# Graph network with two norms: where the first norm, the x0 copies, the degree sums, the bounds' words and the last group stand

## The chip, the core and the metric

The kernel runs on one core of one Trainium2 chip. The metric is the device time of one execution in microseconds (us), median of three runs. TensorE is PE in the rows, VectorE DVE, ScalarE ACT, GpSimd POOL; SP is the queue that issues the DMAs.

## What is computed

```python
# 3125 nodes of 256 features, 50000 edges sorted by dst; dst is denser at low numbers
x = _layernorm(x + _L0_gnn_ref(x, src, dst, edge_weight, L0_gnn_W, L0_gnn_b), axis=-1)
x = _layernorm(x + _L1_gnn_ref(x, edge_index, L1_gnn_W), axis=-1)
...
# _L0_gnn_ref: one weighted sum over edges
msgs = edge_val[:, None] * X[edge_col]
h = jax.ops.segment_sum(msgs, edge_row, num_segments=N_NODES)
return h @ W.T + b
...
# _L1_gnn_ref: gcn_layer five times, x0 is always the first norm's output, relu after each
agg = jax.ops.segment_sum(x[src], dst, num_segments=x.shape[0])
agg = agg / jnp.maximum(deg, 1.0)[:, None]
h = ALPHA * x0 + (1.0 - ALPHA) * agg
return h @ W
```

## The kernel before

Nodes are kept as NB = 25 blocks of 128. All of the graph is turned into dense 128-node blocks of counts (`adj`, fp16, kept in SBUF) and of weights (`wadj`), and every sum over edges is then a matmul. All engines run programs of their own, in an order written out by hand, and meet at semaphores.

**Window stage** (0 to about 728 us). Destinations are cut into windows of 16 nodes, eight to a block (WPB = 8), 196 in all. For a window `all_steps` runs one step, and further ones in a loop whose two bounds come from a table in SBUF, `bounds`, two 16-bit values to a word. In a step POOL subtracts the window's number (`scal`), DVE makes one-hot rows (`lo_rows`, `key_rows`), ACT weighs them, and PE multiplies them into PSUM (lines 1009 to 1015). ACT copies the window (569, 572), DVE adds its low part (768). At the start of each block every engine reads the block's bounds with one register load, `load_block` (line 295: four words, on POOL eight). Between windows PE multiplies the blocks before by the features (`multiply_piece`, 1035) and DVE adds the products to `h` (`add_piece`, 795); the block's eight pieces are spread over its eight windows.

**Norm stage** (about 728 to 819 us). When the last products are in, DVE takes mean and variance of five blocks at a time (`statistics`), ACT takes the roots (`deviation`), DVE makes `rstd` and `shift` (`scales`, `scale_group`), ACT scales each block twice (`scale_blocks`, lines 608 and 610), POOL makes the low half (483), and PE begins to aggregate groups 0 and 1 of the first layer, a block at a time (1110). Between blocks PE also transposes `h` for x0 (`turn_x0`, 1122; two PSUM banks in turn), ACT copies each out into a ring of five (`copy_x0`, 618), and SP stores it (366). From block 8 on PE turns x0 blocks (LAG = 8). Degrees are summed by DVE (`sum_blocks`, 856 and 858) and PE (`sum_degrees`, 1088), and DVE makes their reciprocals (`mean_factors`, 868 and 869).

**Five layers** (about 819 us to the end). In each layer the destinations are NG = 7 groups of 448 columns. For a group PE does 25 blocks of four matmuls (`aggregate`), then DVE makes the mean and adds x0 (926, 928), ACT and DVE make its high and low half in `hT` (655, 934), and PE multiplies by W (`make_blocks`, 1100), placed at block 8 of the next group's aggregation. Layer 0 alone sums the degrees of groups 2 to 6, between blocks 22 and 23 of the group's own aggregation. The last layer's groups are followed by the second norm (`layernorm`) and the stores of the result.

The waits that place the work on PE:

```python
LAG, APART = 8, 3
...
if layer == 0 and b == NB - 2:
    sum_degrees(g)
if b == 8:
    pe.wait_ge(mean_lo, 2 * n if n > 2 else 2)
```

Of the kernel before, what the change touches and what calls it, by code (L numbers as in the profile page):

```python
# [4 lines left out]
def gnn_resnorm_kernel(  # L5
# [25 lines left out]
    P = 128  # L31
# [4 lines left out]
    KC = D // P  # L36
# [178 lines left out]
    def x0_copies(n):  # L215

        return range(max(n - 2, 0) * G, (n - 1) * G if n < NB // G - 1 else NB) if n >= 2 else range(0)

# [56 lines left out]
    def window_registers(eng, name):  # L275


        return [eng.alloc_register(f"{name}{i}") for i in range(1 + WPB)]
# [4 lines left out]

    def load_first(eng, regs):
        words = first_bounds[:].bitcast(I32)
        eng.load(regs[WPB // 2:WPB // 2 + 1], words[0:1, 0:1])
        eng.load(regs[WPB:WPB + 1], words[0:1, 1:2])
        start_, end = halves(eng, regs[WPB // 2], MOST)
        return start_, end, halves(eng, regs[WPB], NCH)[0]

    def load_block(eng, regs, d, chunks=False):
        eng.reg_mov(regs[0], regs[WPB // 2])
        n = 2 if chunks else 1
        words = bounds[:].rearrange("o d m w -> o (d m w)").bitcast(I32).rearrange("o (d m w) -> o d m w", m=2, w=WPB // 2)
        eng.load(regs[1:1 + n * WPB // 2], words[0:1, bass.ds(d, 1), 0:n, :].rearrange("o d m w -> o (d m w)"))
        ends = [x for reg in regs[0:1 + WPB // 2] for x in halves(eng, reg, MOST)][1:]
        first = ([x for reg in regs[1 + WPB // 2:1 + WPB] for x in halves(eng, reg, NCH)] if chunks else [None] * WPB)
        return [(ends[i], ends[i + 1], first[i]) for i in range(WPB)]
# [23 lines left out]
    with nc.Block() as block:  # L322

        @block.sync
        def _(sp):
# [81 lines left out]
        def _(pool):  # L407
# [36 lines left out]
            regs = window_registers(pool, "pool_window")  # L444
# [20 lines left out]
            def block_windows(d, n):  # L465
                windows = load_block(pool, regs, d, True)
                for k in range(n):
                    window_scalars(d * WPB + k + 1, d * (WPB // 2) + (k + 1) // 2, 1 - k % 2, windows[k])
# [64 lines left out]
        def _(act):  # L533
# [42 lines left out]
            def block_windows(d, place_, slot, n):  # L576
                windows = load_block(act, regs, d)
                for k in range(n):
                    pair, side = d * (WPB // 2) + k // 2, k % 2
                    copy_window(place_, slot, k, pair, side, windows[k][0])  # L580
                    weight_rows(pair + side, 1 - side, windows[k])
# [50 lines left out]
            EARLY = 2  # L632
            for n in range(EARLY):
                deviation(n + 1, G)
# [554 lines left out]
```

## Time and profile before

| | us |
|---|---|
| median of three runs | 1556.94 |
| lowest, highest | 1553.76, 1557.53 |
| profiled execution, its own time | 1556.3 |
| its span, first to last instruction | 1554.4 |

The rows further down come from that one profiled execution. The time of an execution is 1.9 us more than its span. A window of the table by stretches is from the span's start.

### The profile page before, as it was taken

The numbers are of one execution on the slowest core, as the hardware profiler recorded it, in microseconds if no ns is written. First come the engines' busy times: TensorE is split into PE (matmuls) and PEld (weight loads), VectorE is DVE, ScalarE is ACT, GpSimd is POOL, SyncE is SP. The second block draws the span as 40 slices with busy tenths as digits, with TensorE's granted clock in tenths as the row PEclk, the third lists the DMA queues.
The fourth block names the chain that finished last, engine by engine and source line by source line (L and its number), as shares of the span: only waits on it lengthen the run. The fifth ranks groups of instructions, "written<-read, shape, count | busy, mean of one in ns | idle before, by whom it ended". The sixth has DMA issues, their size and how long they took to land.

```text
span 1554.4 us, 32013 instructions
## 1 busy us (share of the span) xinstructions
PE 1419.1 (91%) x8448; PEld 796.9 (51%) x8449; DVE 949.9 (61%) x2902; ACT 612.7 (39%) x1700; POOL 186.9 (12%) x729
## 2 busy tenths in 40 slices
PE   3777899999999989899888999999999999999996
PEld 2422455555555555555444555555555555555553
DVE  6566799999999989998836673221222221223344
ACT  1567777777777767676541011110111110110000
POOL 2422222222211111111210000000000000000000
PEclk9999999999999999999889999999999999999998
DMA  3000233333334344435230001101111101131003
GB/s 108 1 0 18 75 63 60 59 61 66 69 66 79 72 72 79 79 78 95 97 121 24 25 25 36 35 20 36 36 36 36 31 23 36 36 121 36 27 28 101
DMA packets 188828, 84.25 MB, mean 54 GB/s; under 512 B 161519, under 2 KB 187363, under 8 KB 188294
## 3 DMA queue, kind: packets, MB, share of 16 engines
q1 hardware_dynamic: 188678, 82.61, 22.6%
q8 instruction: 51, 0.84, 0.2%
q14 instruction: 99, 0.81, 0.2%
HBM read 31.85 MB, written 11.40 MB: 28 GB/s over the span
## 4 chain that ended last, share of the span: by engine, by line
PE 70%; DVE 11%; issue 8%; ACT 6%; ACTq 1%; DMA 1%; DVEq 1%; POOLq 0%; POOL 0%; SPq 0%
PE ps L1110 40%; PE ps L1012 6%; PE ps L1100 5%; PE ps L1015 5%; PE ps L1009 5%; PE ps L1035 5%; DVE h L795 3%; ACT lo_rows L556 2%; ACT wadj L569 2%; DVE lo_rows L780 1%; ACT adj L572 1%; DVE key_rows L782 1%; PE ps L502 1%; DVE lo_rows L786 1%; DVE inv L869 1%
## 5 line engine op out<-in xcount | busy, mean ns | idle before, releaser
L1110 PE MATMUL ps<-adj,xs 128*128 128x448 f16 x3500 | 680.3, 356 | 9.6 <-POOL xs L483 6.3
L1110 PEld LDWEIGHTS ps<-adj,xs 128*128 128x128 f16 x3500 | 345.0, 99 | 328.5 <-issue 17.3
L1035 PE MATMUL ps<-y,wadjT 128*128 (+2 forms) x1875 | 238.7, 273 | 11.9 <-DVE h L795 4.7
L1009 PE MATMUL ps<-key_rows,lo_rows 128*128 128x400 f16 x658 | 220.4, 335 | 29.7 <-DVE key_rows L782 19.9
L556 ACT ACTIVATE lo_rows<-lo_rows,scal 128x128 f16<-128x128 f16 x658 | 231.5, 398 | 29.1 <-DVE lo_rows L780 28.8
L1012 PE MATMUL ps<-key_rows,lo_rows 128*128 128x400 f16 x658 | 221.4, 336 | 22.8 <-ACT lo_rows L556 12.5
L926 DVE TENSOR_TENSOR mean<-ps,inv 128x448 f32<-128x448 f32 x70 | 43.7, 625 | 312.1 <-PE ps L1110 305.1
L655 ACT ACTIVATE hT<-x0T 128x448 f16<-128x448 f32 x70 | 40.4, 577 | 481.1 <-DVE x0T L928 481.1
L1015 PE MATMUL ps<-key_rows,lo_rows 128*128 128x400 f16 x658 | 219.8, 334 | 0.9
L1035 PEld LDWEIGHTS ps<-y,wadjT 128*128 128x128 f16 (+1 forms) x1875 | 174.1, 98 | 77.7 <-issue 27.1
L782 DVE TENSOR_SCALAR key_rows<-iota_key,scal 128x400 f16<-128x400 f16 x658 | 208.4, 317 | 0.2 <-issue 0.2
L795 DVE TENSOR_TENSOR h<-ps,h 128x512 f32<-128x512 f32 (+1 forms) x325 | 204.3, 660 | 5.8 <-PE ps L1035 5.8
L458 POOL TENSOR_TENSOR scal<-tab,win_key 128x4 f32 (+1 forms) x658 | 145.7, 224 | 513.4 <-ACT lo_rows L556 328.1
L780 DVE TENSOR_SCALAR lo_rows<-iota_lo,scal 128x128 f16<-128x128 f16 x658 | 163.2, 248 | 54.8 <-PE ps L1015 25.9
L569 ACT ACTIVATE wadj<-ps 128x400 f16<-128x400 f32 x196 | 98.8, 504 | 161.5 <-PE ps L1015 149.9
L559 ACT ACTIVATE lo_rows<-lo_rows,scal 128x128 f16<-128x128 f16 x329 | 129.4, 393 | 0.0
L1009 PEld LDWEIGHTS ps<-key_rows,lo_rows 128*128 128x128 f16 x658 | 64.1, 97 | 107.4 <-issue 50.6
L768 DVE TENSOR_TENSOR wadj<-ps,wadj 128x400 f16<-128x400 f32 x196 | 111.4, 568 | 12.6 <-ACT wadj L569 11.3
L1012 PEld LDWEIGHTS ps<-key_rows,lo_rows 128*128 128x128 f16 x658 | 64.1, 97 | 100.9 <-ACT lo_rows L556 71.3
L940 DVE SCALAR_TENSOR_TENSOR xs<-ps,xs 128x256 f16<-128x256 f32 x100 | 42.5, 425 | 108.4 <-ACT xs L659 108.4
L572 ACT ACTIVATE adj<-ps 128x400 f32 (+1 forms) x196 | 97.5, 498 | 0.0
L1100 PE MATMUL ps<-w1s,hT 128*128 128x256 f16 x750 | 90.2, 277 | 4.2 <-DVE hT L934 3.8
(125 smaller groups left out, 725.3 us busy)
## 6 DMA issues: line engine op xcount, KB each, us to landing
x0T<-x0T_scratch SPq DMA_DIRECT2D x35, 448.0 KB, 3.8
inv<-inv_scratch SPq DMA_DIRECT2D x28, 224.0 KB, 3.8
x_scratch<-h SPq DMA_DIRECT2D x5, 640.0 KB, 2.9
x0T_scratch<-x0T_ring SPq DMA_DIRECT2D x25, 128.0 KB, 2.2
h<-x_scratch SPq DMA_DIRECT2D x1, 3200.0 KB, 10.4
h<-in_x SPq DMA_DIRECT2D x1, 3072.0 KB
wadjT<-wadj SPq DMA_TRANSPOSE x192, 2.7
adj_scratch<-adj SPq DMA_DIRECT2D x1, 1600.0 KB, 5.7
```

What stands on the lines that cost most here:

```text
L458: nc.gpsimd.tensor_tensor(out=scal[:, s, q, :], in0=tab[:, chunk + q, :], in1=win_key[:, w, :], op=ALU.subtract).then_inc(scal_ready[s][q], 1)
L556: nc.scalar.activation(rows[:, q, 1, :], rows[:, q, 0, :], ACT.Copy, scale=scal[:, s, q, 2:3]).then_inc(wh_made[s][q], 1)
L569: nc.scalar.activation(wadj[slot][:, :, 0, bass.ds(column, WIN)], ps[:, WGT + side, 0:NB * WIN].rearrange("p (b j) -> p b j", j=WIN), ACT. ...
L780: nc.vector.tensor_scalar(rows[:, q, 0, :], iota_lo[:], scal[:, s, q, 1:2], None, ALU.is_equal).then_inc(lo_made[s][q], 1)
L782: nc.vector.tensor_scalar(key_rows[s][:, q], iota_key[:], scal[:, s, q, 0:1], None, ALU.is_equal).then_inc(key_made[s][q], 1)
L795: nc.vector.tensor_tensor(out=h[:, 2 * q:2 * q + n, :], in0=ps[:, L0B + q % 4, 0:n * D].rearrange("p (b c) -> p b c", c=D), in1=h[:, 2 * q ...
L1009: nc.tensor.matmul(ps[:, CNT + side, 0:NB * WIN], lo_rows[s][:, q, 0, :], keys, start=first, stop=True, skip_group_check=True)
L1012: nc.tensor.matmul(ps[:, WGT + side, 0:NB * WIN], lo_rows[s][:, q, 1, :], keys, start=first, stop=True, skip_group_check=True)
L1015: nc.tensor.matmul(ps[:, WGT + side, 0:NB * WIN], lo_rows[s][:, q, 2, :], keys, start=False, stop=True, skip_group_check=True).then_inc(ro ...
L1035: last = nc.tensor.matmul(to, wadjT[p % SLOTS][0:rows, b - PIECES[p][0], a, :], y[0:rows, d * 2 + c, :], start=(n == 0), stop=(n == 2))
L1100: last = nc.tensor.matmul(ps[:, ZL + b % NZL, 0:D], hT[:, k, a, at_:at_ + P], w1s[:, k, c, :], start=(n == 0), stop=(n == 3 * KC - 1))
L1110: last = nc.tensor.matmul(ps[:, AGG + n % 2 * 2 + k, 0:GW], xs[:, layer % 2, b, c, k * P:(k + 1) * P], adj[:, g * GH:(g + 1) * GH, b, :], ...
```

## The change

1. **Bounds word by word.** `load_block` is gone. `load_word` loads one word (two windows' bounds; POOL loads two words), and `block_bounds` calls it after every second window: four loads in a block instead of one. The first word of the next block is loaded at the end of the block, ahead of the loop's back edge.
2. **First norm.** The statistics of the first five blocks stand where they stood (after piece 4); their scales follow after piece 5, before those of the second five are gathered. ACT scales all 25 blocks before it copies any x0 block, and the root for the next five stands after the second of five blocks. SP stores all x1 blocks first, then the x0 blocks, and loads the first x0T group after store 8. LAG is 12.
3. **Degree sums.** The sums of groups 0 and 1 move from blocks 14 and 20 to block 16 and to the end of the loop; those of groups 2 to 6 move to block 2 of the next group, and there `make_blocks` moves from block 8 to block 14.
4. **Last group by halves.** Its aggregation runs for all blocks of the first feature half, then of the second; DVE and ACT finish the first half meanwhile, and the product with W runs by halves. Four blocks are open at once, so the last block's product has PSUM bank 4 (`z_bank`). The last group's `bn_stats` follow each block.

```diff
+    def load_word(eng, regs, d, j):
+        words = bounds[:].rearrange("o d m w -> o (d m w)").bitcast(I32).rearrange("o (d m w) -> o d m w", m=2, w=WORDS)
+        for m in range(len(regs) // WORDS):
+            eng.load(regs[m * WORDS + j:m * WORDS + j + 1],
+                     words[0:1, bass.ds(d, 1), m:m + 1, j:j + 1].rearrange("o d m w -> o (d m w)"))
...
+        load_word(eng, regs, 0, 0)
+        return start_, end, first
+    def block_bounds(eng, regs, d, n):
+        end = halves(eng, regs[WORDS - 1], MOST)[1]
+        for k in range(0, n, 2):
+            ends = halves(eng, regs[k // 2], MOST)
+            first = halves(eng, regs[WORDS + k // 2], NCH) if len(regs) > WORDS else (None, None)
+            yield end, ends[0], first[0]
+            yield ends[0], ends[1], first[1]
+            end = ends[1]
+            if k + 2 < n:
+                load_word(eng, regs, d, k // 2 + 1)
+            elif n == WPB:
+                load_word(eng, regs, d + 1, 0)
...
+    def z_bank(b):
+        return ZL + b % NZL if b < NB - 1 else DEGB
...
-                for b in x0_copies(n):
-                    store_x0T(b)
+            def load_x0T(layer, g):
+                if layer + g > 0:
+                    sp.wait_ge(mean_lo, 2 * (layer * NG + g))
+                else:
+                    sp.wait_ge(w1_split, 1)
+                if layer == 0:
+                    for b in range(g * GW // P, min((g + 1) * GW // P + 1, NB)):
+                        sp.wait_ge(x0_stored[b % XR], 16 * (b // XR + 1))
+                sp.dma_start(x0T[:], x0T_dram[:, :, g * GW:(g + 1) * GW]).then_inc(x0T_loaded, 16)
+            for b in range(NB):
+                store_x0T(b)
+                if b == GW // P + XR:
+                    load_x0T(0, 0)
             for layer in range(LAYERS):
                 for g in range(NG):
                     if layer + g > 0:
-                        sp.wait_ge(mean_lo, 2 * (layer * NG + g))
-                    else:
-                        sp.wait_ge(w1_split, 1)
-                    if layer == 0:
-                        for b in range(min((g + 1) * GW // P + 1, NB)):
-                            if b >= g * GW // P:
-                                sp.wait_ge(x0_stored[b % XR], 16 * (b // XR + 1))
-                    sp.dma_start(x0T[:], x0T_dram[:, :, g * GW:(g + 1) * GW]).then_inc(x0T_loaded, 16)
+                        load_x0T(layer, g)
...
-            def scale_blocks(n):
-                act.wait_ge(x1_scaled, n + 1)
-                for b in range(n * G, (n + 1) * G):
+            def scale_blocks(blocks):
+                for b in blocks:
...
-            EARLY = 2
-            for n in range(EARLY):
-                deviation(n + 1, G)
+            deviation(1, G)
             act.wait_ge(l0_done, count(l0_done, NB * NB))
             for n in range(NB // G):
-                scale_blocks(n)
-                if n + EARLY < NB // G:
-                    deviation(n + EARLY + 1, G)
-                copy_x0(x0_copies(n))
+                act.wait_ge(x1_scaled, n + 1)
+                scale_blocks(range(n * G, n * G + 2))
+                if n + 1 < NB // G:
+                    deviation(n + 2, G)
+                scale_blocks(range(n * G + 2, (n + 1) * G))
+            copy_x0(range(NB))
...
-                if p in (4, 6):
-                    n = p // 2 - 2
+                if p == 4:
                     dve.wait_ge(l0_added, count(l0_added, (NB - 1) * NPAIR + PAIRS[p][-1] + 1))
-                    statistics(norm_group(n), n + 1)
-                    if n > 0:
-                        scale_group(n - 1)
-            normed_groups = 2
+                    group_statistics(0)
+                elif p == 5:
+                    scale_group(0)
             dve.wait_ge(l0_added, count(l0_added, NB * NPAIR))
-            for n in range(normed_groups, NB // G):
-                scale_group(n - 1)
-                statistics(norm_group(n), n + 1)
-            dve.wait_ge(w1_copied, 1)
-            nc.vector.tensor_tensor(out=w1s[:, :, 1, :], in0=w1, in1=w1s[:, :, 0, :],
-                                    op=ALU.subtract).then_inc(w1_split, 1)
-            scale_group(NB // G - 1)
+            for n in range(1, NB // G):
+                group_statistics(n)
+                if n == 1:
+                    dve.wait_ge(w1_copied, 1)
+                    nc.vector.tensor_tensor(out=w1s[:, :, 1, :], in0=w1, in1=w1s[:, :, 0, :],
+                                            op=ALU.subtract).then_inc(w1_split, 1)
+                scale_group(n)
...
+                    def low_half(k):
+                        dve.wait_ge(mean_hi, 2 * n + k + 1)
+                        nc.vector.tensor_tensor(out=hT[:, k, 1, at_:at_ + GW], in0=x0T[:, k, :],
+                                                in1=hT[:, k, 0, at_:at_ + GW], op=ALU.subtract).then_inc(mean_lo, 1)
+                    if n >= 2:
+                        dve.wait_ge(out_done, hT_free(layer, g))
...
+                        if n == LAYERS * NG - 1:
+                            low_half(k)
...
+                            if g == NG - 1:
+                                dve.wait_ge(out_added, b + 1)
+                                last = nc.vector.bn_stats(stat[:, b - blocks[0], :], h[:, b, :])
+                        if g < NG - 1:
+                            dve.wait_ge(out_added, blocks[-1] + 1)
+                            gather(blocks)
+                        else:
+                            link(last)
...
+            def make_half(b, at_, k):
+                for n, (a, c) in enumerate(((0, 0), (0, 1), (1, 0))):
+                    last = nc.tensor.matmul(ps[:, z_bank(b), 0:D], hT[:, k, a, at_:at_ + P], w1s[:, k, c, :],
+                                            start=(k == 0 and n == 0), stop=(k == KC - 1 and n == 2), skip_group_check=True)
+                return last
...
-            LAG, APART = 8, 3
+            LAG, APART = 12, 3
...
-                if b == 14:
+                if b == 16:
                     sum_degrees(0)
-                if b == 20:
-                    sum_degrees(1)
+            sum_degrees(1)
...
+                    if n == LAYERS * NG - 1:
+                        break
                     for b in range(NB):
-                        if layer == 0 and b == NB - 2:
-                            sum_degrees(g)
-                        if b == 8:
+                        if 3 <= n <= NG and b == 2:
+                            sum_degrees(n - 1)
+                        if b == (14 if 3 <= n <= NG else 8):
...
+            layer, g = LAYERS - 1, NG - 1
+            for k in range(KC):
+                for b in range(NB):
+                    if k == 0 and b == 16:
+                        pe.wait_ge(mean_lo, 2 * (layer * NG + g))
+                        make_blocks(layer, g - 1)
+                    aggregate(layer, b, (g,), (k,))
+            last_blocks = group_blocks(g)
+            assert len(last_blocks) <= NZL + 1
+            for k in range(KC):
+                pe.wait_ge(mean_lo, 2 * (layer * NG + g) + k + 1)
+                for b, at_ in last_blocks:
+                    if k == 0 and b < NB - 1:
+                        pe.wait_ge(out_added, b + 1 - NZL)
+                    last = make_half(b, at_, k)
+                    if k == KC - 1:
+                        last.then_inc(out_done, 1)
```

ACT in the norm stage, before, around the third and fourth five blocks (`xs` and `h` are a block's two scalings, `ln` the root, `x0T_ring` the x0 copy):

```order
L608 ACTIVATE xs<-h,shift,rstd 128x256
L610 ACTIVATE h<-h,shift,rstd 128x256
L603 ACTIVATE ln<-ln 128x5
L618 ACTIVATE x0T_ring<-ps 128x256 x5
L608 ACTIVATE xs<-h,shift,rstd 128x256
L610 ACTIVATE h<-h,shift,rstd 128x256
```

ACT now, at the stage's start:

```order
L624 ACT_TABLE_LOAD
L624 ACTIVATE ln<-ln 128x5
L628 ACTIVATE xs<-h,shift,rstd 128x256
L630 ACTIVATE h<-h,shift,rstd 128x256
L628 ACTIVATE xs<-h,shift,rstd 128x256
L630 ACTIVATE h<-h,shift,rstd 128x256
L624 ACTIVATE ln<-ln 128x5
L628 ACTIVATE xs<-h,shift,rstd 128x256
```

and at its end:

```order
L628 ACTIVATE xs<-h,shift,rstd 128x256
L630 ACTIVATE h<-h,shift,rstd 128x256
L638 ACTIVATE x0T_ring<-ps 128x256 x25
L675 ACTIVATE hT<-x0T 128x448 x2
L679 ACTIVATE xs<-ps 128x256 x3
```

The second root has moved behind two blocks' scalings, and all 25 x0 copies behind the last scaling.

PE at the start of the layers, before (`adj,xs` is the aggregation, eight matmuls to a block; `identf,h` are x0 transposes, two to a block; `ones_layers` a degree sum):

```order
L1110 MATMUL ps<-adj,xs 128x448 x72
L1122 MATMUL ps<-identf,h 128x128 x4
L1110 MATMUL ps<-adj,xs 128x448 x8
L1122 MATMUL ps<-identf,h 128x128 x4
L1110 MATMUL ps<-adj,xs 128x448 x8
```

and now:

```order
L1148 MATMUL ps<-adj,xs 128x448 x104
L1160 MATMUL ps<-identf,h 128x128 x6
L1148 MATMUL ps<-adj,xs 128x448 x8
L1160 MATMUL ps<-identf,h 128x128 x4
L1148 MATMUL ps<-adj,xs 128x448 x8
```

Four more blocks stand ahead of the first transpose, and two or three x0 blocks follow each block.

PE where group 2 of layer 0 ends and group 3 begins, before (`w1s,hT` is the product with W):

```order
L1100 MATMUL ps<-w1s,hT 128x256 x24
L1110 MATMUL ps<-adj,xs 128x448 x24
L1088 MATMUL ps<-halves_sum,ones_layers 128x448 x2
L1088 MATMUL ps<-adj,ones_layers 128x448
L1110 MATMUL ps<-adj,xs 128x448 x40
L1100 MATMUL ps<-w1s,hT 128x256 x18
```

and now:

```order
L1129 MATMUL ps<-w1s,hT 128x256 x24
L1148 MATMUL ps<-adj,xs 128x448 x40
L1124 MATMUL ps<-halves_sum,ones_layers 128x448 x2
L1124 MATMUL ps<-adj,ones_layers 128x448
L1148 MATMUL ps<-adj,xs 128x448 x48
L1129 MATMUL ps<-w1s,hT 128x256 x18
```

The degree sum has 16 more matmuls ahead of it, and the product with W stands 48 matmuls behind the sum instead of 40.

DVE between two windows of one block, before (the copy's low part, then the next window's one-hot rows):

```order
L304 UNCONDITIONAL_BRANCH
L768 TENSOR_TENSOR wadj_53<-ps,wadj_53 128x25x16
L780 TENSOR_SCALAR lo_rows_89<-iota_lo,scal 128x128
L782 TENSOR_SCALAR key_rows_90<-iota_key,scal 128x400
L780 TENSOR_SCALAR lo_rows_89<-iota_lo,scal 128x128
L782 TENSOR_SCALAR key_rows_90<-iota_key,scal 128x400
```

and now:

```order
L317 UNCONDITIONAL_BRANCH
L788 TENSOR_TENSOR wadj_53<-ps,wadj_53 128x25x16
L286 TENSOR_LOAD bounds
L280 ISA
L800 TENSOR_SCALAR lo_rows_89<-iota_lo,scal 128x128
L802 TENSOR_SCALAR key_rows_90<-iota_key,scal 128x400
```

A load of one word and a move of its registers stand ahead of every second window.

## Rows read from the trace of the kernel before

**Rows 1.** Busy time by stretch, us: PE, PEld, DVE, ACT, POOL; clock, DMA, GB/s.

```profile
600.00:700.00 100.00, 91.15 (x603) 53.37 (x602) 94.75 (x306) 69.78 (x199) 17.86 (x82) 1.00 0.43 79
```

**Rows 2.** The chain that ended last: start us, us, what.

```profile
847.56 9.25 PE ps L1110 x40
...
947.68 18.92 PE ps L1110 x100
966.60 1.97 PE ps L1100 x18
```

**Rows 3.** Bounds' register loads by engine (ns least/mean/most); then one word.

```profile
L295 DVEq TENSOR_LOAD <-bounds x25: 341/345/802, 90.7 to 716.6; - x25
L295 ACTq TENSOR_LOAD <-bounds x25: 305/309/737, 91.0 to 717.7; - x25
L295 PEldq TENSOR_LOAD <-bounds x25: 332/364/834, 91.8 to 718.1; - x25
...
L287 POOLq TENSOR_LOAD <-first_bounds x1: 298/298/298, 63.7 to 63.7; - x1
```

**Rows 4.** Timeline, ACT mid-block and at a block's start; DVE at a back edge.

```profile
695.68 0.50 ACT L569 ACTIVATE wadj<-ps 128x400 f16<-128x400 f32 x1 [0.62 <-PE ps L1015]
...
698.25 0.51 ACT L569 ACTIVATE wadj<-ps 128x400 f16<-128x400 f32 x1 [0.80 <-PE ps L1015]
...
549.02 0.26 DVE L780 TENSOR_SCALAR lo_rows<-iota_lo,scal 128x128 f16<-128x128 f16 x1 [3.08 <-issue]
```

**Rows 5.** Timeline of DVE, norm stage.

```profile
748.93 1.88 DVE L795 TENSOR_TENSOR h<-ps,h 128x512 f32<-128x512 f32 x3
...
754.18 0.17 DVE L881 SCALAR_TENSOR_TENSOR shift<-mean_var,rstd 128x5 f32<-128x5 f32 x1
...
795.87 0.62 DVE L868 TENSOR_SCALAR inv<-ps 128x448 f32<-128x448 f32 x1 [17.22 <-PE ps L1088]
796.53 2.95 DVE L869 RECIPROCAL inv<-inv 128x448 f32<-128x448 f32 x1
...
816.71 0.63 DVE L926 TENSOR_TENSOR mean<-ps,inv 128x448 f32<-128x448 f32 x1 [3.20 <-DMA x0T<-x0T_scratch]
```

**Rows 6.** Timeline of ACT, norm stage.

```profile
754.45 0.60 ACT L608 ACTIVATE xs<-h,shift,rstd 128x256 f16<-128x256 f32 x1 [0.94 <-DVE shift L881]
...
775.23 0.66 ACT L618 ACTIVATE x0T_ring<-ps 128x256 f32<-128x256 f32 x2 [1.29 <-PE ps L1122]
...
792.56 0.59 ACT L608 ACTIVATE xs<-h,shift,rstd 128x256 f16<-128x256 f32 x1
793.05 0.59 ACT L610 ACTIVATE h<-h,shift,rstd 128x256 f32<-128x256 f32 x1
```

**Rows 7.** Timeline of PE, norm stage and group 2.

```profile
756.43 16.60 PE L1110 MATMUL ps<-adj,xs 128*128 128x448 f16 x72 [6.26 <-POOL xs L483]
...
774.81 0.60 PE L1122 MATMUL ps<-identf,h 128*128 128x128 f32 x4
775.25 1.68 PE L1110 MATMUL ps<-adj,xs 128*128 128x448 f16 x8
...
782.89 0.66 PE L1122 MATMUL ps<-identf,h 128*128 128x128 f32 x2 [3.79 <-ACT x0T_ring L618]
783.34 3.03 PE L1110 MATMUL ps<-adj,xs 128*128 128x448 f16 x8
...
819.44 7.91 PE L1110 MATMUL ps<-adj,xs 128*128 128x448 f16 x32 [3.31 <-DVE x0T L928]
...
846.82 0.55 PE L1088 MATMUL ps<-halves_sum,ones_layers 128*128 128x448 f16 x2 [3.53 <-DVE halves_sum L858]
```

**Rows 8.** Timeline of the tail.

```profile
1533.93 0.62 DVE L926 TENSOR_TENSOR mean<-ps,inv 128x448 f32<-128x448 f32 x1 [7.43 <-PE ps L1110]
...
1537.93 5.30 PE L1100 MATMUL ps<-w1s,hT 128*128 128x256 f16 x24 [3.75 <-DVE hT L934]
...
1543.72 1.40 DVE L826 BATCH_NORM_STATS2 stat<-h 128x6 f32<-128x256 f32 x4
```

More of the change, by code:

```diff
@@ L282, in halves @@
                 (eng.snap(word) & 0xFFFF, (eng.snap(word) >> 16) & 0xFFFF)]
+    def load_word(eng, regs, d, j):
[3 more added lines that the diff above has]
+                     words[0:1, bass.ds(d, 1), m:m + 1, j:j + 1].rearrange("o d m w -> o (d m w)"))
     def load_first(eng, regs):
         words = first_bounds[:].bitcast(I32)
[L286 to L298, printed above, removed]
+        for m in range(len(regs) // WORDS):
+            eng.load(regs[(m + 1) * WORDS - 1:(m + 1) * WORDS], words[0:1, m:m + 1])
+        start_, end = halves(eng, regs[WORDS - 1], MOST)
+        first = halves(eng, regs[-1], NCH)[0] if len(regs) > WORDS else None
+        load_word(eng, regs, 0, 0)
[12 more added lines that the diff above has]
+                load_word(eng, regs, d + 1, 0)
     def all_steps(eng, pair, side, window, one_step):
@@ L576, in block_windows @@
             def block_windows(d, place_, slot, n):
-                windows = load_block(act, regs, d)
-                for k in range(n):
+                for k, window in enumerate(block_bounds(act, regs, d, n)):
                     pair, side = d * (WPB // 2) + k // 2, k % 2
-                    copy_window(place_, slot, k, pair, side, windows[k][0])
-                    weight_rows(pair + side, 1 - side, windows[k])
+                    copy_window(place_, slot, k, pair, side, window[0])
+                    weight_rows(pair + side, 1 - side, window)
             def wadj_place_free(d):
@@ L799, in block_windows @@
             def block_windows(d, slot, n, before):
-                windows = load_block(dve, regs, d)
-                for k in range(n):
+                for k, window in enumerate(block_bounds(dve, regs, d, n)):
                     pair, side = d * (WPB // 2) + k // 2, k % 2
-                    onehot_steps(pair + side, 1 - side, windows[k])
+                    onehot_steps(pair + side, 1 - side, window)
                     weights_lo(d * WPB + k, slot, k * WIN, side)
@@ L821, in _, with gather @@
                 add_piece(NB - 2, p)
-            def statistics(blocks, n):
-                w = len(blocks)
+            def gather(blocks):
                 for j, b in enumerate(blocks):
@@ L827, in statistics @@
                 link(last)
+            def statistics(blocks, n):
+                w = len(blocks)
                 for j, b in enumerate(blocks):
@@ L875, in norm_group, with group_statistics @@
                 return range(n * G, (n + 1) * G)
+            def group_statistics(n):
+                gather(norm_group(n))
+                statistics(norm_group(n), n + 1)
             def scale_group(n):
@@ L1096, in make_blocks, with aggregate @@
                         pe.wait_ge(out_added, b + 1 - NZL)
-                    n = 0
                     for k in range(KC):
-                        for a, c in ((0, 0), (0, 1), (1, 0)):
-                            last = nc.tensor.matmul(ps[:, ZL + b % NZL, 0:D], hT[:, k, a, at_:at_ + P], w1s[:, k, c, :],
-                                                    start=(n == 0), stop=(n == 3 * KC - 1))
-                            n += 1
+                        last = make_half(b, at_, k)
                     last.then_inc(out_done, 1)
-            def aggregate(layer, b, groups):
-                for k in range(KC):
+            def aggregate(layer, b, groups, halves=range(KC)):
+                for k in halves:
                     for c in range(2):
```

38 lines of the change are left out of this document (15 added, 23 removed).

## The prediction

> **What bounds the kernel now.** I read three views: busy time by stretch, the chain that ended last, and the timelines where PE idles. The span of the profiled execution is 1554.4 us, its own time 1556.3.
>
> The window stage (to about 728 us) holds nearly half of the time. PE is busy 91% of it and DVE 95% [rows 1]: the two pass each other little slack, and ACT closes the cycle, since a window cannot end before ACT has copied PSUM. Between windows of one block ACT is idle 0.62 us ahead of that copy, at a block's start 0.80 us [rows 4]. An instruction added to all engines there costs only what these idle pieces don't hold.
>
> The layers are PE's: a group's 100 matmuls follow one another in 18.92 us, and the product with W takes 1.97 [rows 2]. That is 0.189 us a matmul, 1.51 us for eight. Nothing of this changes.
>
> Between them PE starves. It waits 6.26 us for the first block, then takes 16.60 us for 72 matmuls where 13.6 would do; it waits 3.79 us behind ACT's x0 copies, with eight matmuls in 3.03 us right after (twice their time), a second such pair follows later, and group 2 begins 3.31 us late; 3.53 us more go to a degree sum [rows 7]. After an idle piece of over 3 us PE thus also runs for a while at half rate, which makes each such piece dearer than it looks. The last such place is the tail: a 3.75 us wait, then 24 products in 5.30 us [rows 8].
>
> **(a) Bounds word by word.** One load of four words costs ACT 0.309 us, PE 0.364, DVE 0.345; the only one-word load shown takes 0.298 [rows 3]. So the time is in the load, not in the words, and three more a block mean 72 more on each engine. Around a load stand register moves; what both cost at a block's start is 0.80 − 0.62 = 0.18 us beyond the mid-block wait [rows 4]. Removed at the 20 ordinary block starts: 20 × 0.18 = 3.6 us. At the four back edges DVE stands 3.08 us [rows 4]; the load and the moves, about 0.45 us by my estimate (0.309 and half as much for the moves), leave that stretch, since the next word is loaded ahead of the branch: 4 × 0.45 = 1.8. Together −5.4 us.
> Against it stand the 72 new places. ACT's 0.31 us lies in its 0.62 us idle piece; PE's queue is ahead of its work there; DVE, the fullest, has its load behind `weights_lo`, where I count 0.35 us against a stage with 5% of slack. That is where a cost could show. Its bounds: nothing, if it lies under the waits; or fully, load and moves, PE's 0.364 and 0.17 for the moves (my estimate, about half a load) = 0.53 us, 72 × 0.53 = 38 us. The rows of the block start, where the same load with more moves shows as 0.18 us and not 0.5, are nearest. I take −4 of the −5.4 us, for some residue.
> By the Trainium skill ("DMA: Bandwidth & Descriptors", "Latency and other measured facts") a `tensor_load` has a floor of some 600 ns; by that figure 72 loads would be an estimated 43 us if exposed, and the change slower. The trace does not agree: 298 to 364 ns is the mean here [rows 3].
>
> **(b) First norm.** Before, the first five blocks' `shift` came at 754.35 us, because the second five's statistics stood ahead of it [rows 5]. Now it follows piece 5: one add of 0.63 us from 748.93, and six small operations 0.2 us apart (0.17 each [rows 5]): 750.9. ACT starts at about 750.95 instead of 754.45 [rows 6]. It scales two blocks (a scaling starts 0.49 us after the one before [rows 6], 0.985 a block, to 752.9), then must wait for the second root: DVE has four adds left (0.63 each) and about 2.4 us of statistics (what 750.81 to 754.18 holds beside the small ones [rows 5]), so until about 755.7. Then 23 blocks at 0.985 and three roots: the last scaling ends at 778.8 instead of 793.6.
> PE starts 1.98 us behind ACT, as before: 752.95. Thirteen blocks take 16.60 + 4 × 1.51 us, two x0 turns 0.22 each (four matmuls move the next work by 0.44 [rows 7]): 776.0. The third turn needs a copy, and ACT's copies stand behind its last scaling: PE waits to about 779.2. That wait is new, 3.3 us, in the place of two of 3.79; I let it cost another 1.5 us of half rate. Then nine blocks (13.6), 23 turns (5.1), two degree sums (1.1; 0.55 each [rows 7]), and a third turn in every second block that waits for a copy (ACT's take 0.33 each; 4 × 0.43): 802.2. From there DVE: clamp and reciprocal 3.6 us [rows 5], four halves of means 2.7, handoffs: group 2 starts at 808.9 instead of 819.44. The wait of 3.20 us for the x0T load ahead of the mean [rows 5] is gone, since SP issues that load after store 8. Term: **−10.5 us**. Bounds: −13 without the second piece of half rate, −6 if x0 stores and copies, now all in one run, take 4.5 us longer.
>
> **(c) Degree sums.** From 819.44 to the end of group 3's block 8 (847.56 + 9.25 = 856.8) go 37.4 us [rows 2, 7]. The work in it is 132 matmuls (24.9), two products (3.9) and one sum (0.6), 29.4 us. Moving the sum behind two blocks of the next group gives DVE 3 us more than before for `halves_sum`; a stall of about 0.9 stays, and no 3.5 us idle piece halves the rate. I take 31.8: −5.6 (−3.9 if 2.6 us of stall stay, −6.5 with none). `make_blocks` then stands at block 14, because DVE has the reciprocal (3.6 us) to do between: 12 blocks of four matmuls, 9 us, for 3.6 + 2.7 us and ACT's part, so 1 to 2 us of slack. Each later sum of layer 0 spares about 0.3 us of a wait at block 8: four of them, −1.1 (an estimate; the chain shows 9.25 us for 40 matmuls there and 7.6 would do). Term: **−6.7 us**.
>
> **(d) Last group.** Before: DVE's first mean at T = 1533.93, the products at 1537.93, at half rate, and the last `bn_stats` ends at 1545.12, T + 11.2 [rows 8]. Now only the second half is left when PE ends: one mean, one add, ACT's half and DVE's low part, so the products start at T + 2.8; twelve of them at the same rate take 2.65; an add of one block (0.4 to 0.45, from the 0.63 us of an add of two [rows 5]) and one `bn_stats` (0.35, a quarter of 1.40) follow with their handoffs: T + 6.6. T itself moves little, for the same matmuls are done. Term: **−4.7 us**, −4 to −5.
>
> **Sum.** −4 − 10.5 − 6.7 − 4.7 = −25.9: span 1528.5, own time 1530.4. The median of before lies 0.6 above the profiled time; I predict 1530.5.
>
> **The rivals.**
> *R1, loads partly seen.* DVE is 95% busy [rows 1], so a part of its loads shows, although the adds of the blocks before lie between. With 0.2 us of each of the 72: +14.4 us on top of the −4, 1545. Speaks for it: the 5% of slack. Against it: ACT's idle 0.62 us, which says that DVE is not what ACT waits for last.
> *R2, slower.* All of a load is seen, because the registers are needed by the very next step: the engine's queue cannot run ahead past it, PE's 0.53 us comes after each second window, and 38 us stand in place of −4: 1530.5 + 42 = 1572. Break-even is at about 0.36 us a load (26 / 72), slower by over 0.3% from 0.43. Speaks for it: DVE's share. Against it: the 0.18 us of the block start. The Trainium skill's floor of a `tensor_load`, told under (a), would be this case.
> *R3, the norm's gain is lost.* The x0 copies, all behind the last scaling, and their stores hold the means of groups 0 and 1 until 819 as before: 1530.5 + 10.5 = 1541. Speaks for it: before, a copy shared ACT's gaps; against it, 25 copies are 8.3 us, and 23 turns spread over nine blocks are 20.
> *R4, the product at block 14 comes too early* for the reciprocal and the mean, by 1 to 3 us, in five groups: +5 to +15, 1536 to 1545. I count it with the forecast's upper side.
> *R5, no change:* what idles is only moved. That needs all four terms to fail.
>
> **How the numbers follow.** Forecast with R4 0.78, R1 0.10, R2 0.05, R3 0.05, R5 0.02. The lower end takes the good bounds of the terms (−5.4 − 13 − 7.6 − 5 = −31: 1525.5) and a little beyond, 1520; the upper one reaches to R1 and R3, 1546. A difference of 0.3% (4.7 us) is about what measurement can tell. R1, R3 and the forecast are all beyond it: faster 0.92; same 0.03; slower 0.05.
>
> **What would show it.** (a) ACT's wait ahead of its copy equal (near 0.62) at block starts and elsewhere, the last window at about 724 instead of 728; if DVE's or ACT's waits grow by 0.2 behind each second window, R1 or R2. (b) ACT's first scaling near 751, a pause of 2.6 us after four scalings, the last near 778.8, PE's one long wait ending near 779, group 2 at 809 less what (a) gained. (c) No wait over 1 us ahead of a degree sum in group 3. (d) 2.8 us from the last aggregation to the products. The forecast is wrong if loads cost more than 0.2 us each or if group 2 still starts 17 us after PE's last x0 turn.

## The result and the profile after

Median 1529.62 us (1528.81 to 1531.05, 4 runs) against 1555.35 (1553.67 to 1557.53); the ratio is 0.9836, 95% interval 0.9823 to 0.9850. Predicted were 1530.5. The profiled execution has a span of 1528.4 us.

The whole change splits at four matmuls whose starts can be read in both traces (the last product ahead of the norm; the first of group 2; the first of layer 1's group 1; the last aggregation):

| stretch | before | after | difference | predicted |
|---|---|---|---|---|
| start to last product | 749.90 | 746.69 | −3.2 | −4 |
| to group 2 | 69.5 | 58.8 | −10.8 | −10.5 |
| to layer 1's group 1 | 140.9 | 133.4 | −7.5 | −6.7 |
| to the last aggregation | 573.4 | 573.4 | 0 | 0 |
| to the end | 20.6 | 16.1 | −4.5 | −4.7 |
| sum | 1554.4 | 1528.4 | −26.0 | −25.9 |

Busy time in the window stage, as in [rows 1]:

```profile
600.00:700.00 100.00, 92.60 (x610) 53.67 (x609) 95.66 (x309) 70.11 (x201) 18.06 (x84) 1.00 0.42 80
```

PE is busy 92.6% instead of 91.2: more matmuls (x610 for x603) fit into the 100 us.

ACT in the norm stage, beside [rows 6]:

```profile
747.42 0.60 ACT L628 ACTIVATE xs<-h,shift,rstd 128x256 f16<-128x256 f32 x1 [1.54 <-DVE shift L906]
...
751.94 0.21 ACT L624 ACTIVATE ln<-ln 128x5 f32<-128x5 f32 x1 [2.44 <-DVE ln L852]
...
774.45 0.59 ACT L630 ACTIVATE h<-h,shift,rstd 128x256 f32<-128x256 f32 x1
774.95 0.63 ACT L638 ACTIVATE x0T_ring<-ps 128x256 f32<-128x256 f32 x2
```

After four scalings ACT stands 2.44 us for the second root, and its last scaling starts at 774.45. From the last product (746.69) these are the times predicted, to 0.6 us.

PE from the last product to group 3, beside [rows 7]:

```profile
749.41 21.49 PE L1148 MATMUL ps<-adj,xs 128*128 128x448 f16 x104 [2.30 <-POOL xs L505]
770.74 0.60 PE L1160 MATMUL ps<-identf,h 128*128 128x128 f32 x4
775.45 0.41 PE L1160 MATMUL ps<-identf,h 128*128 128x128 f32 x2 [4.12 <-ACT x0T_ring L638]
775.70 2.21 PE L1148 MATMUL ps<-adj,xs 128*128 128x448 f16 x8
777.70 1.06 PE L1160 MATMUL ps<-identf,h 128*128 128x128 f32 x4
778.56 2.45 PE L1148 MATMUL ps<-adj,xs 128*128 128x448 f16 x8
...
781.79 0.41 PE L1160 MATMUL ps<-identf,h 128*128 128x128 f32 x2 [0.35 <-ACT x0T_ring L638]
...
805.48 6.23 PE L1148 MATMUL ps<-adj,xs 128*128 128x448 f16 x32 [1.69 <-DVE x0T L959]
...
831.17 0.55 PE L1124 MATMUL ps<-halves_sum,ones_layers 128*128 128x448 f16 x2 [0.50 <-DVE halves_sum L879]
```

The 6.26 us wait is 2.30, the two of 3.79 have become one of 4.12, and the reader sees half rate behind it: eight matmuls in 2.21 and 2.45 us, where 1.68 is the row of full rate (from 775.45 to 781.01 the mean granted clock is 0.69 of full speed, 1.2 GHz in a part of it and 2.4 in the rest). Ahead of group 2 PE waits 1.69 us and then runs 32 matmuls in 6.23 us; in [rows 7] it waited 3.31 and took 7.91. The 3.53 us ahead of group 2's degree sum are 0.50.

DVE ahead of group 2, beside [rows 5]:

```profile
799.29 0.62 DVE L889 TENSOR_SCALAR inv<-ps 128x448 f32<-128x448 f32 x1 [1.15 <-PE ps L1124]
799.95 2.95 DVE L890 RECIPROCAL inv<-inv 128x448 f32<-128x448 f32 x1
802.82 0.56 DVE L957 TENSOR_TENSOR mean<-ps,inv 128x448 f32<-128x448 f32 x1
```

The mean no longer waits for the x0T load; group 1's reciprocal is what stands ahead of it now.

The tail, beside [rows 8]:

```profile
1512.51 1.47 PE L1129 MATMUL ps<-w1s,hT 128*128 128x256 f16 x12
1512.71 0.62 DVE L957 TENSOR_TENSOR mean<-ps,inv 128x448 f32<-128x448 f32 x1 [5.20 <-PE ps L1148]
...
1515.32 1.48 PE L1129 MATMUL ps<-w1s,hT 128*128 128x256 f16 x12 [1.34 <-DVE hT L948]
...
1518.67 0.43 DVE L983 BATCH_NORM_STATS2 stat<-h 128x6 f32<-128x256 f32 x1
```

From DVE's first mean 2.6 us to the products, 6.4 us to the end of the last `bn_stats` (predicted 2.8 and 6.6). But the twelve products take 1.48 us, not 2.65: they run at full rate (granted clock 1.00), and DVE's pairs of add and `bn_stats`, 0.79 us a block, set the pace.

### The profile page after: what moved, and what is told of

The parts are those of the page before. It is cut to its first block, busy times and chain, and to the rows that moved or that the text cites. A ratio compares the mean times of both kernels' runs of the same rounds, so it can differ in the third digit from the quotient of the medians.

```text
span 1528.4 us, 32804 instructions
## 1 busy us (share of the span) xinstructions
PE 1411.8 (92%) x8448; PEld 794.4 (52%) x8449; DVE 953.3 (62%) x2902; ACT 612.4 (40%) x1700; POOL 189.5 (12%) x729
## 4 chain that ended last, share of the span: by engine, by line
PE 70%; DVE 11%; issue 8%; ACT 6%; DVEq 1%; ACTq 1%; POOLq 1%; POOL 0%; DMA 0%; SPq 0%
PE ps L1148 41%; PE ps L1049 6%; PE ps L1129 5%; PE ps L1072 5%; PE ps L1046 5%; PE ps L1052 5%; DVE h L815 4%; ACT lo_rows L578 2%; ACT wadj L591 2%; DVE lo_rows L800 2%; DVE key_rows L802 1%; DVE lo_rows L806 1%; PE ps L524 1%; ACT adj L594 1%; ACT xs L628 1%
## 5 line engine op out<-in xcount | busy, mean ns | idle before, releaser
L1148 PE MATMUL ps<-adj,xs 128*128 128x448 f16 x3500 | 673.4, 353 | 4.0 <-POOL xs L505 2.3
L1046 PEld LDWEIGHTS ps<-key_rows,lo_rows 128*128 128x128 f16 x658 | 64.3, 98 | 106.1 <-issue 46.6
L1049 PEld LDWEIGHTS ps<-key_rows,lo_rows 128*128 128x128 f16 x658 | 64.2, 98 | 98.7 <-ACT lo_rows L578 68.7
L1052 PEld LDWEIGHTS ps<-key_rows,lo_rows 128*128 128x128 f16 x658 | 64.3, 98 | 52.0 <-DVE lo_rows L806 10.8
```

The lines of the kernel that those rows point to most:

```text
L1046: nc.tensor.matmul(ps[:, CNT + side, 0:NB * WIN], lo_rows[s][:, q, 0, :], keys, start=first, stop=True, skip_group_check=True)
L1049: nc.tensor.matmul(ps[:, WGT + side, 0:NB * WIN], lo_rows[s][:, q, 1, :], keys, start=first, stop=True, skip_group_check=True)
L1052: nc.tensor.matmul(ps[:, WGT + side, 0:NB * WIN], lo_rows[s][:, q, 2, :], keys, start=False, stop=True, skip_group_check=True).then_inc(ro ...
L1148: last = nc.tensor.matmul(ps[:, AGG + n % 2 * 2 + k, 0:GW], xs[:, layer % 2, b, c, k * P:(k + 1) * P], adj[:, g * GH:(g + 1) * GH, b, :], ...
```

## The experiments

Twelve kernels. The first four are the kernel before with one part of the change each, run on one chip (before there: 1555.59 us).

**Part 1 alone.** `load_word` and `block_bounds` in the kernel before, nothing else.

> The kernel before with part 1 alone (one-word loads of the bounds). Theory A, terms add up: the last products before the norm end 3.4 us earlier, as in the changed kernel, and nothing later moves; about -3.5 us, 1552 of 1555.4. Rival R2, each extra load is seen with 0.5 us: +38 us. Rival B, the early end is given back in the norm stage, whose two long waits end with ACT: 0.

Measured: 1551.9 us, ratio 0.9979 (0.9963 to 0.9995): −3.7 us, with an interval that reaches from −0.8 to −5.8. R1 and R2 fall. So does B: the stretch from the last product to group 2 takes 69.1 us in this trace and 69.5 in the kernel before. The time from DVE's first to its last copy of a window's low part splits it further: 622.5 to 623.2 us in the four kernels without part 1, 617.3 to 618.2 in seven of the ten with it, 619.3 in the other three, v1 among them, which had a short stretch of half clock (granted 0.50) near 637 us. So the loop gains 5.1 us (mean of the four against mean of the seven). Of this 2.4 us lie in the two intervals around a block's edge, from the copy of window 7 to that of window 1; another 2.6 lie between the copies of windows 2 and 5 of a block (counted from 0), where I had expected nothing, and why is open. Two things give back part: the last product comes 0.7 us later behind the last window (in the changed kernel's trace a DMA transpose now stands on the chain ahead of these products, and PE waits 0.43 us for it),

```profile
725.25 4.42 DMA wadjT<-wadj
...
729.73 1.16 PE L1072 MATMUL ps<-y,wadjT 128*128 128x256 f16 x9 [0.43 <-DMA wadjT<-wadj]
```

and the first window starts later, which the fifth experiment takes up.

**Part 2 alone.** The norm stage: scales, scalings, stores, LAG 12, sums of groups 0 and 1.

> The kernel before with part 2 alone (norm stage: early scales, scalings ahead of all x0 copies, the store order, LAG 12, the sums of groups 0 and 1 later). Theory A: the stretch from the last product (749.67) to group 2 (819.44 before) takes 59.2 us instead of 69.8, -10.6 us, about 1544.8. Rival R3, the copies in one run hold the means: near 0. Rival C, part of the gain hangs on the degree sums of part 3: less than -7.

Measured: 1541.85 us, ratio 0.9911 (0.9892 to 0.9930): −13.7. The stretch to group 2 is 59.0 us, −10.6 as in Theory A; R3 and C fall. The other 3 to 4 us come from behind it: group 2 up to its degree sum is 1.7 us shorter, since it now starts behind a wait of 1.69 us at full rate, and the tail is 2.5 us shorter although its work was not changed:

```profile
809.06 6.23 PE L1129 MATMUL ps<-adj,xs 128*128 128x448 f16 x32 [1.69 <-DVE x0T L947]
...
1525.70 2.79 PE L1110 MATMUL ps<-w1s,hT 128*128 128x256 f16 x24 [3.75 <-DVE hT L936]
```

The same 24 products behind the same 3.75 us took 5.30 us in [rows 8]. The granted clock was 0.50 there and is 1.00 here. Whether half rate follows a wait of this length is thus not decided by its length alone.

**Part 3 alone.** The sums of groups 2 to 6 and the product at block 14.

> The kernel before with part 3 alone (the sums of groups 2 to 6 at block 2 of the next group, the product with W at block 14). Theory A: the wait ahead of group 2's sum falls from 3.53 to 0.5 us and the half rate behind it is gone; -6.4 us by the end of group 3's sum and -1.1 us in groups 4 to 7, together -7.5, about 1547.9. Rival R4, the product at block 14 waits for the reciprocal: a wait of 1 to 3 us in each of five groups, 0 to +7.

Measured: 1548.49 us, ratio 0.9956 (0.9936 to 0.9976): −7.1. The wait ahead of the sum is 0.49 us, and PE doesn't wait ahead of the product at block 14, so R4 does not occur:

```profile
845.31 0.55 PE L1108 MATMUL ps<-halves_sum,ones_layers 128*128 128x448 f16 x2 [0.49 <-DVE halves_sum L868]
```

The median is near the expected −7.5, but not by its terms. In the profiled run the stretch from group 2 to layer 1's group 1 is −5.9, and the tail again ran at full rate (−2.5), so of the −7.5 in the table some 1.6 us belong to part 2, which lets group 2 start at full rate.

**Part 4 alone.** The last group by halves.

> The kernel before with part 4 alone (the last group by halves). Theory A: from the last aggregation to the end 15.7 us instead of 20.5, -4.8 us, about 1550.6. Rival D: the aggregation by halves costs PE what the tail gains, since the two halves no longer share an order: 0 to -3.

Measured: 1551.09 us, ratio 0.9972 (0.9959 to 0.9985): −4.5; the tail is 16.0 us. Rival D falls: from layer 1's group 1 to the last aggregation it takes 573.4 us as before. Against a tail that happens to run at full rate (some 18.05 us in the two runs above) the halves are worth 2.0 us only.

**The first word of block 0 behind window 0.** From here the base is the changed kernel; the next four ran on another chip (before there: 1552.45 us).

```diff
-        load_word(eng, regs, 0, 0)
         return start_, end, first
...
+            load_word(pool, regs, 0, 0)
```

> The changed kernel with the first word of block 0 loaded behind window 0 instead of ahead of it, on all engines. Theory A: that load is what delays the first `scal` of POOL by 1.0 us and window 0 by 1.3 us; -1.3 us against the changed kernel (1529.6), so 1528.3, and DVE's first copy of a window near 103.4 instead of 104.6 us. Rival: the late start is the launch's own scatter (102.2 to 103.4 us in the kernels without part 1): no change.

The added line stands on each engine behind its window 0. POOL's first `scal`, in the kernel before and in the changed one:

```profile
64.50 0.20 POOL L458 TENSOR_TENSOR scal<-tab,win_key 128x4 f32<-128x4 bf16 x1 [0.57 <-issue]
```

```profile
65.54 0.44 POOL L481 TENSOR_TENSOR scal<-tab,win_key 128x4 f32<-128x4 bf16 x2 [1.59 <-issue]
```

With the late load it comes at 64.41 again. But only some 0.35 us of it reach the window: PE's first one-hot product stands 1.85 us behind the end of its last matmul instead of 2.20. Theory A's size is wrong. From that matmul's end to DVE's first copy it is 38.3 us before, 38.6 in the kernels with part 1 whose first window runs at full rate, 39.6 to 39.7 in those where it runs at half rate (4 of 8), and 38.2 and 39.3 in the two kernels with the late load. So the load costs 0.3 to 0.4 us and the half rate 1.0, and half rate comes without the load ahead of the window too, in one of these two. None of the four kernels without part 1 showed it, five of the ten with it did; what decides it is open. Median 1530.65, equal to its neighbour below: 0.3 us is too little for the medians to show, so the traces decide.

**Each load twice.**

```diff
-        for m in range(len(regs) // WORDS):
+        for m in 2 * list(range(len(regs) // WORDS)):
```

> The changed kernel with each one-word load of the bounds issued twice into the same register: 98 more on PE, ACT and DVE, 196 more on POOL, 24 of the 98 ahead of a loop's back edge or a block's start. Theory A, a load lies under waits that exist anyway: under 0.05 us each, 0 to +5 us. R1: 0.2 us each, +20. R2, a load is seen in full (0.28 to 0.31 us each): +29.

Measured: 1530.75 us. This says nothing on the price of a load, for the second load of the same word isn't in the trace:

```profile
L286 ACTq TENSOR_LOAD <-bounds x98: 273/279/421, 65.7 to 717.5; - x98
L286 DVEq TENSOR_LOAD <-bounds x98: 300/305/390, 66.2 to 718.4; - x98
```

98 loads, as in the changed kernel, and 32804 instructions in all, as there: the program that ran has no second load. It serves as a repeat of that kernel on this chip: a span of 1528.6 against 1528.4, the window loop 617.9 against 617.8.

**LAG 8.**

> The changed kernel with LAG 8 instead of 12: PE aggregates 9 blocks before its third x0 turn stops it, instead of 13. Theory A: the stop ends with ACT's first copy at about 775 whatever stood before it, so four blocks of 1.51 us move behind it: +6.0 us, less 4 x 0.35 for fewer waits in the turns (fewer turns to a block), near +4.5: 1534. Rival: the x0 turns and copies, not the blocks, set the end of the stage: 0 to +1.

Measured: 1533.38 us, 2.6 above the repeat of the changed kernel on this chip; in the traces the stretch to group 2 is 63.4 us, +4.6, as in Theory A. In its trace the last product itself came 1.7 us earlier than in the repeat's, mostly because the first window ran at full rate, which is why the whole shows less than the stretch. PE's wait grows by what the four blocks had filled, and the second degree sum comes to wait too:

```profile
774.03 1.08 PE L1160 MATMUL ps<-identf,h 128*128 128x128 f32 x4 [8.66 <-ACT x0T_ring L638]
...
801.71 0.55 PE L1124 MATMUL ps<-halves_sum,ones_layers 128*128 128x448 f16 x2 [1.46 <-DVE halves_sum L879]
```

**Scales late.** DVE's order and ACT's roots as before, the scalings ahead of all copies.

> The changed kernel with the order of statistics, scales and roots of the kernel before (the first scales behind the second five's statistics, two roots ahead), all 25 scalings still ahead of the copies. Theory A: PE starts 3.5 us later, but has 4.1 us to wait at its third turn anyway; ACT starts 3.5 us later and has no pause of 2.4 us in exchange, so its last scaling ends about 1 us later: +1.0 us, 1530.6. Rival: all of the 3.5 us goes through: 1533.1.

Measured: 1530.76 us, equal. The stretch to group 2 is 58.6 us, 0.2 less than with early scales. Counted from the last product PE starts 3.8 us later, but its stop is short:

```profile
755.04 22.41 PE L1151 MATMUL ps<-adj,xs 128*128 128x448 f16 x104 [6.26 <-POOL xs L505]
777.28 0.60 PE L1163 MATMUL ps<-identf,h 128*128 128x128 f32 x4
778.72 0.41 PE L1163 MATMUL ps<-identf,h 128*128 128x128 f32 x2 [0.83 <-ACT x0T_ring L638]
778.96 1.68 PE L1151 MATMUL ps<-adj,xs 128*128 128x448 f16 x8
```

The first copy comes 1.4 us later, and the 1.7 us of half rate behind a stop of 4.12 us are not there. So the early scales, the part of the norm that the prediction began with, were worth nothing as long as PE stops for the copies. Whether they are worth something at LAG 15, where that stop is gone, was not tried.

**The product at block 8 again** (this and the next three ran on a third chip; before there: 1553.51 us).

> The changed kernel with the product with W at block 8 again in groups 3 to 7, the degree sums still at block 2 of the next group. Theory A: after a sum DVE needs 3.6 us for the reciprocal and 4 us to the last low half, while six blocks of PE last 4.5 us; so PE waits 2.5 to 3.3 us ahead of the product in each of five groups, and some of that is doubled by half rate: +13 to +20 us, about 1545. Rival: DVE has what it needs by block 8, the move to block 14 was not needed: 0.

Measured: 1552.07 us, ratio 0.9989 (0.9975 to 1.0003), 22 above the changed kernel's median and above the 13 to 20 expected. All but 1.4 us of the gain is gone, and the interval doesn't tell the rest from nothing.

```profile
838.52 2.14 PE L1129 MATMUL ps<-w1s,hT 128*128 128x256 f16 x18 [3.14 <-DVE hT L948]
...
863.29 4.25 PE L1129 MATMUL ps<-w1s,hT 128*128 128x256 f16 x24 [3.14 <-DVE hT L948]
...
916.82 2.79 PE L1129 MATMUL ps<-w1s,hT 128*128 128x256 f16 x24 [3.14 <-DVE hT L948]
```

Five waits of 3.14 us are 15.7; in three of the five places half rate follows (4.25 us for the 24 products that elsewhere take 2.79), which makes 21.6 us in the trace. This is R4's mechanism, and it shows what the move of the product bought: with the sum at block 2 it must stand later than block 8. From the sum's start to the product's it takes 8.42 us when the product waits for DVE; in the changed kernel PE gets to the product 9.66 us behind the sum (831.17 to 840.83), which leaves 1.2 us of slack at block 14. Blocks between 8 and 14 were not tried.

**Sums of groups 0 and 1 at blocks 13 and 18.**

> The changed kernel with the degree sums of groups 0 and 1 behind blocks 13 and 18 instead of 16 and 21. Theory A: the reciprocal of group 1 (3.6 us behind the last sum) is what holds the first means and group 2; with it early, group 2 starts with the end of PE's work on group 0 and the means, 1.5 us earlier: 1528.1. Rival: the means wait for the x0T load or for PE alone: 0, or later, if halves_sum is not ready at block 13.

Measured: 1528.94 us; the stretch to group 2 is 58.4 us, −0.4. The wait ahead of group 2 does fall, from 1.69 to 0.22 us, as Theory A has it; but half rate behind PE's stop lasted longer in this run (the sum at 777.58 took 0.95 us instead of 0.54), which took back most of the rest:

```profile
773.74 3.19 PE L1148 MATMUL ps<-adj,xs 128*128 128x448 f16 x8
...
802.76 1.50 PE L1148 MATMUL ps<-adj,xs 128*128 128x448 f16 x7 [0.22 <-DVE x0T L959]
```

**LAG 15.**

> The changed kernel with LAG 15: PE aggregates 16 blocks before its third x0 turn. Theory A: PE's 4.1 us wait for the first copy and the half rate behind it (1.7 us) are filled with three blocks; against it stand some 6 more turns that wait 0.35 us for a copy with 0.25 us around it. Group 2 3 us earlier, about 1526.5. Rival: with the turns packed into seven blocks the copies (ACT, two banks) become the bound: 0 to +3.

Measured: 1527.22 us; the stretch is 55.7 us, −3.1, as forecast. The longest wait on a copy is 0.69 us, and no half rate follows. The ratio to before, 0.9828 (0.9809 to 0.9848), overlaps the changed kernel's, so it is the trace that shows the gain.

```profile
787.53 0.78 PE L1160 MATMUL ps<-identf,h 128*128 128x128 f32 x4 [0.69 <-ACT x0T_ring L638]
```

**LAG 15, turns behind half blocks, late first load.**

```diff
-                aggregate(0, b, (0, 1))
...
-                while b >= LAG and turned_x0 * (NB - APART - LAG) < (b - LAG + 1) * NB:
-                    turn_x0(turned_x0)
-                    turned_x0 += 1
+                for k in range(KC):
+                    aggregate(0, b, (0, 1), (k,))
...
+                    while b >= LAG and turned_x0 * KC * (NB - APART - LAG) < (KC * (b - LAG) + k + 1) * NB:
+                        turn_x0(turned_x0)
+                        turned_x0 += 1
```

> The changed kernel with LAG 15, the x0 turns placed behind each half of a block's aggregation instead of behind the block, and the first word of block 0 loaded behind window 0. Theory A: no wait of 4 us, no half rate behind it, a copy has half a block (0.76 us) to be done in: group 2 starts 6 to 7.5 us earlier relative to the last product, and 0.4 us from the first window: about 1522.5. Rival: DVE's second halves_sum and reciprocal (10.7 us behind the first sum) hold the means: -3, 1526.5.

Measured: 1525.14 us, ratio to before 0.9819 (0.9797 to 0.9840); the best of all, though the interval overlaps the changed kernel's 0.9823 to 0.9850. Its span is 1523.3 against 1528.4, and the stretch to group 2 is 55.5 us, −3.3 where −6 to −7.5 were expected. The rival named is not what held it; a wait that neither theory had did, on PE and on ACT:

```profile
785.98 0.51 PE L1163 MATMUL ps<-identf,h 128*128 128x128 f32 x2 [1.98 <-ACT x0T_ring L639]
786.28 1.70 PE L1151 MATMUL ps<-adj,xs 128*128 128x448 f16 x4
```

```profile
785.45 0.76 ACT L639 ACTIVATE x0T_ring<-ps 128x256 f32<-128x256 f32 x2 [2.22 <-DMA x0T_scratch<-x0T_ring]
```

```profile
779.90 0.51 SPq L382 DMA_DIRECT2D x0T_scratch<-x0T_ring  x1
780.59 0.58 SPq L397 DMA_DIRECT2D x0T<-x0T_scratch  x1
781.22 8.15 SPq L382 DMA_DIRECT2D x0T_scratch<-x0T_ring  x9
```

The ring of five is full: behind the x0T load on SP's queue the stores land late, ACT waits 2.22 us for a place, PE 1.98 us for ACT, and four matmuls then take 1.70 us instead of 0.92. The traces have each DMA's landing: the stores ahead of the load took 2.1 to 2.7 us from issue to landing, the load 4.40, the five stores behind it 4.15, 3.88, 3.60, 3.27 and 2.98. LAG 15 has the same pattern (4.00 to 2.81 behind the load), and there ACT waits 1.75 us for a place. That the load is the cause is still inferred; a kernel with it further back was not tried.

## Why the prediction was right, point by point

- *What bounds the kernel.* Right. The layers did not change (573.4 us in both), and the gain came from the four places named.
- *(a)* The sum was near (−3.2 for −4), its parts were not. The −3.2 is no accident of one pair of traces: the last product starts at 748.2 to 750.1 us in the four kernels without part 1 and at 744.3 to 748.5 in the ten with it, 3.1 us apart in the mean. The price of 72 more loads that R1 and R2 feared does not show: the loop is 5.1 us shorter with them. ACT's wait at the block's start of [rows 4] fell only from 0.80 to 0.74 us (at 694.87), not to 0.62, so the step "20 × 0.18" failed; half of the gain lies inside the blocks. The step "4 × 0.45" held at one back edge of four: there DVE stood 3.08 us and now stands 2.59 (at 547.49), but the four together fell only from 10.4 to 9.3 us. I had no step for the first window (+0.3, and +1.0 of half rate in this run) and none for the transposes (+0.7). What one load costs by itself stays open. The Trainium skill's floor of some 600 ns for a `tensor_load` ("DMA: Bandwidth & Descriptors", "Latency and other measured facts") does not hold for these loads, which read a table in SBUF: in the changed kernel 98 loads have a median of 278 ns on ACT and 305 on DVE (the middle figure of such a row is the median; for [rows 3] I called it the mean, which changes no step).
- *(b)* Right in the sum (−10.8 for −10.5) and in the places of ACT's pause and PE's stop. The step "first five blocks' `shift`" was counted as the start of the gain; the run with late scales shows that it added nothing. LAG 12 did 4.6 us of it. The sentence that PE runs at half rate "after an idle piece of over 3 us" doesn't hold as a rule: behind 3.75 us the tail ran at full rate in two of four kernels. The scalings in one run and the x0T load were changed only together with the rest, so their shares were not separated.
- *(c)* −7.5 for −6.7. The mis-sized term is the half rate at the start of group 2, which I had not put into any term: the rows [rows 7] showed it (32 matmuls in 7.91 us), and part 2 removed it. The stretch for which I took 31.8 us takes 31.0 in the changed kernel and 32.7 with part 3 alone, which is −5.9 in all. In its sum the two products were counted as 3.9 us; the second has 24 matmuls and takes 2.6, so they are 4.6, which the allowance for stalls covered. The expected 1 to 2 us of slack ahead of the product at block 14 were 1.2, enough for no wait to appear in the trace.
- *(d)* −4.5 for −4.7, by a different way: products at full rate (1.48 us for 2.65), and DVE as the pace (0.79 us a block). Before, half rate cost 2.5 us of the tail in this execution, and in the two kernels with parts 2 and 3 alone nothing. That the term came out is thus partly luck: it was worked out against a tail at half rate, and against one at full rate the halves are worth 2.0.
- *Rivals.* R1, R2, R3 and R5 fell. R4's mechanism is real, and at block 8 it costs 22 us; at block 14 it did not occur.
- *The total.* A miss of 0.9 us is nearer than the working could promise: the terms are off by +0.8, −0.3, −0.8 and +0.2 us and cancel, and single pieces of half rate, which come in some executions and not in others, are worth 1.0 us (first window) to 2.5 us (tail) each.

The parts alone sum to −3.7 − 13.7 − 7.1 − 4.5 = −29.0 us, 3 us more than the whole gave. The intervals of the four are ±2.0 to ±3.1 us each, so a surplus of 3 us is not clear of the noise. The traces show where one can come from: in the profiled runs of parts 2 and 3 the tail was 2.5 us shorter by full rate alone, a gain that the halves of part 4 then take for themselves. How often the other executions had it isn't known, so such a surplus would be explained in kind, not in size.

## What to carry to other kernels

Cost an edit at the stop that follows it: an earlier start of PE is worth nothing while it next waits for the same late engine, and filling that stop with blocks (LAG) was worth more than starting earlier. When a step is moved to hide its latency, move its consumer by the whole chain behind it; the degree sum without the product's move would have given back some 22 of 26 us. Read an execution's half-rate pieces before comparing single profiles: two kernels with the same wait differed by 2.5 us in the tail.

## What the runs showed of the hardware

- After a wait PE sometimes ran at half rate, sometimes not, at equal length: behind 3.75 us, 24 products took 5.30 us in two kernels (granted clock 0.50, that is 1.2 GHz) and 2.79 in two (1.00, 2.4 GHz); behind 3.14 us, half rate followed in three of five places of one run; behind 1.98 us it followed once, behind 1.69 us in none of the runs shown. The Trainium skill ("TensorE: Matmul & The Clock Gate", "What's actually happening") says that the number of slow matmuls of one kernel varies from run to run with the clock gate's phase at the kernel's start. The rows here, taken in the middle and at the end of kernels, show a spread of that kind; no run shows what it comes from.
- A one-word register load from SBUF takes 278 ns on ACT and 305 on DVE (medians in the changed kernel), a four-word one 309 and 345 [rows 3]: on these two engines three more words add 31 and 40 ns.
- A second, identical register load written behind the first was not in the program that ran (98 loads, not 196); a kernel that doubles a cost has to be counted in its trace.
- Small stores issued on SP's queue right behind a 448 KB load land late: 4.15 us from issue to landing for the first and 2.98 for the fifth, where 2.1 to 2.2 are usual.
